# Transposing the second layer's attention weights on two 64-row tiles

## What was changed

Layer 1 now uses layer 0's function for the transposes: for each of the eight 128-column blocks of `T`, two transposes of 64 query rows each, one on the upper and one on the lower 64 rows of the array, into two banks. A bank then holds 64 queries by all keys, where it held 128 queries by half of the keys, and the copies write `PT` accordingly, in eight runs of 64 elements. All waits on the banks stand ahead of the first transpose of a step. Layer 1's scores stay as they are, on 96 rows of the array.

```diff
-        def pt_half(l, i, part):
+        def pt_half(i, part):
             dst, src = PT[:, pt_slot(i), :, :], ps[:, t_bank(i, part), :]
-            if l == 0:
-                return dst[:, :, part * 64:part * 64 + 64], src.rearrange("p (k q) -> p k q", k=QT)
-            return dst[:, part * 4:part * 4 + 4, :], src.rearrange("p (k q) -> p k q", k=4)
+            return dst[:, :, part * 64:part * 64 + 64], src.rearrange("p (k q) -> p k q", k=QT)
...
-            def turn_step(b, i):
+            def turn_step(b, l, i):
                 for part in range(2):
                     if 2 * i + part < 3:
-                        pe.wait_ge(proj_done, b * 2 * PROJ + 1 + last_in_bank(0, PROJ, t_bank(i, part)))
+                        pe.wait_ge(proj_done, b * 2 * PROJ + l * PROJ + 1 + last_in_bank(l, PROJ, t_bank(i, part)))
                 if i >= 2:
-                    wait_evac_b(pe, b, 0, i - 1, acts_b(0, i - 2))
+                    wait_evac_b(pe, b, l, i - 1, acts_b(l, i - 2))
                 if i >= 1:
-                    pe.wait_ge(pt_evacA, b * NSTEP + i)
-                wait_alone(pe, exp_ready, b * NSTEP + i + 1)
+                    pe.wait_ge(pt_evacA, b * NSTEP + STEP0[l] + i)
+                wait_alone(pe, exp_ready, b * NSTEP + STEP0[l] + i + 1)
                 for k in range(QT):
                     for j in range(2):
                         at = slice(64 * j, 64 * j + 64)
                         mm = pe.transpose(ps[:, t_bank(i, j), k * 64:(k + 1) * 64],
-                                          t_slot(0, i)[at, k * P:(k + 1) * P], ident[at, at])
+                                          t_slot(l, i)[at, k * P:(k + 1) * P], ident[at, at])
                         if k == QT - 1:
                             mm.then_inc(pt_ready, 1)
...
-                        if l == 0 and 0 <= i < n:
-                            turn_step(b, i)
-                        if l == 1 and 0 <= i < n:
-                            pe.wait_ge(exp_ready, b * NSTEP + STEP0[l] + i + 1)
-                            for part in range(2):
-                                if 2 * i + part < 3:
-                                    pe.wait_ge(proj_done, b * 2 * PROJ + l * PROJ + 1 + last_in_bank(l, PROJ, t_bank(i, part)))
-                                if part == 0 and i >= 2:
-                                    wait_evac_b(pe, b, l, i - 1, acts_b(l, i - 2))
-                                if part == 1 and i >= 1:
-                                    pe.wait_ge(pt_evacA, b * NSTEP + STEP0[l] + i)
-                                for k in range(4):
-                                    kk = part * 4 + k
-                                    mm = pe.transpose(ps[:, t_bank(i, part), k * P:(k + 1) * P],
-                                                      t_slot(l, i)[:, kk * P:(kk + 1) * P], ident[:])
-                                mm.then_inc(pt_ready, 1)
+                        if 0 <= i < n:
+                            turn_step(b, l, i)
```

More of the change, by code:

```diff
@@ L901, in _ @@
                                     wait_stacks(act, b, l, KT - 1, q)
-                            nc.scalar.copy(*pt_half(l, i, 0)).then_inc(pt_evacA, 1)
+                            nc.scalar.copy(*pt_half(i, 0)).then_inc(pt_evacA, 1)
                             if acts_b(l, i):
                                 act.wait_ge(pt_ready, b * 2 * NSTEP + 2 * (STEP0[l] + i) + 2)
-                                nc.scalar.copy(*pt_half(l, i, 1)).then_inc(pt_evacB[1], 1)
+                                nc.scalar.copy(*pt_half(i, 1)).then_inc(pt_evacB[1], 1)
                         for s in exps_at(l, i):
@@ L1035, in _ @@
                                     wait_stacks(dve, b, l, KT - 1, q)
-                            nc.vector.tensor_copy(*pt_half(l, i, 1)).then_inc(pt_evacB[0], 1)
+                            nc.vector.tensor_copy(*pt_half(i, 1)).then_inc(pt_evacB[0], 1)
                         if i == n:
```

## What the kernel has to compute

```python
# second layer, the part that the change touches
scores = jnp.einsum('bhqd,bhkd->bhqk', q, k) / jnp.sqrt(HD)
scores = scores + beta * adj_e
scores = jnp.where(adj_e > 0, scores, -9e15)
probs = jax.nn.softmax(scores, axis=-1)
out = jnp.einsum('bhqk,bhkd->bhqd', probs, v)
...
x = _layernorm(x + _L0_gnn_ref(x, adj, ...))
x = _layernorm(x + _L1_gnn_ref(x, adj, ...))
```

## The kernel as it stood

| what | value |
|---|---|
| time, median of 3 runs | 4567.58 us (4563.65 to 4568.02) |
| the profiled execution | 4567.72 us, its span 4565.3 us |
| granted TensorE clock, mean | 0.992 of full speed |
| TensorE matmul busy | 4338.0 us (95%) |
| TensorE weight load busy | 3832.5 us (84%) |
| ScalarE busy | 3150.0 us (69%) |
| VectorE busy | 3068.9 us (67%) |
| GpSimd busy | 1134.0 us (25%) |

### Profiler output for the unedited kernel

How to read it: one execution, slowest core, us unless ns; L and a number is a source line. 1 busy time by engine, 2 the same in 40 slices (tenths; PEclk the granted TensorE clock), 3 DMA queues, 4 the chain that set the end, 5 groups by cost and what they waited for, 6 DMA issues and landing times.

```text
span 4565.3 us, 133191 instructions
## 1 busy us (share of the span) xinstructions
PE 4338.0 (95%) x48396; PEld 3832.5 (84%) x48396; DVE 3068.9 (67%) x5896; ACT 3150.0 (69%) x5901; POOL 1134.0 (25%) x1206
## 2 busy tenths in 40 slices
PE   1999999999999999999999999999999999999998
PEld 1888888888898788987889878898788987888877
DVE  2664976559764697646966479664796647956488
ACT  2763877649685496855968469683696837967388
POOL 1022420224202342023410234102431024310243
PEclk9999999999999999999999999999999999999999
DMA  7132221331212312123120231212312203123031
GB/s 285 50 128 50 53 67 41 124 69 39 78 30 119 72 39 74 30 118 77 41 73 26 118 77 44 74 47 92 85 45 70 97 38 92 48 61 133 17 77 61
DMA packets 112178, 337.74 MB, mean 74 GB/s; under 512 B 20416, under 2 KB 43584, under 8 KB 107968
## 3 DMA queue, kind: packets, MB, share of 16 engines
q1 hardware_dynamic: 101424, 305.66, 20.8%
q0 software_dynamic: 10128, 23.62, 2.4%
HBM read 236.01 MB, written 30.28 MB: 58 GB/s over the span
## 4 chain that ended last, share of the span: by engine, by line
issue 46%; PE 38%; POOL 8%; DMA 2%; ACT 2%; DVE 2%; SPq 1%; POOLq 0%; DVEq 0%; ACTq 0%
PE ps L1219 16%; PE ps L1260 8%; PE ps L1129 8%; POOL stat L536 2%; PE ps L1070 2%; PE ps L1071 2%; PE ps L1072 2%; DMA arena<-stg 1%; POOL O L781 1%; POOL X L770 1%; POOL X L777 1%; POOL stat L534 1%; SPq L413 1%; ACT arena L423 1%; DMA O<-in_L_gnn_w 1%
## 5 line engine op out<-in xcount | busy, mean ns | idle before, releaser
L910 ACT ACTIVATE T<-T,nmax 128x1024 f32<-128x1024 f32 x1264 | 1458.6, 1158 | 82.3 <-DVE nmax L1022 82.3
L1022 DVE CUSTOM_DVE_ANT_0 T<-ps,A 128x1024 f32<-128x1024 f32 x1184 | 1413.1, 1220 | 136.4 <-PE ps L1149 136.4
L902 ACT COPY PT<-ps 128x512 f32<-128x512 f32 x1280 | 746.4, 584 | 200.9 <-PE ps L1178 124.7
L1260 PE MATMUL ps<-PT,V 128*48 128x128 f32 (+1 forms) x20480 | 875.5, 274 | 0.0
L1260 PEld LDWEIGHTS ps<-PT,V 128*48 128x48 f32 (+1 forms) x20480 | 758.6, 115 | 84.7 <-issue 67.9
L1219 PE MATMUL ps<-ident,T 128*128 128x128 f32 x6016 | 794.2, 275 | 5.5 <-ACT PT L902 5.4
L1219 PEld LDWEIGHTS ps<-ident,T 128*128 128x128 f32 x6016 | 689.0, 141 | 121.8 <-issue 39.1
L534 POOL TENSOR_TENSOR stat<-stat,small 128x1 f32<-128x1 f32 x256 | 68.3, 267 | 2470.1 <-ACT V L918 1861.0
L1036 DVE COPY PT<-ps 128x512 f32<-128x512 f32 x832 | 571.8, 687 | 115.8 <-PE ps L1219 107.9
L1129 PE MATMUL ps<-arena 96*128 96x512 f32 x1536 | 556.8, 444 | 19.3 <-DVE nmax L1022 17.8
L1149 PE MATMUL ps<-arena 48*128 48x512 f32 x3072 | 450.3, 413 | 3.3 <-issue 3.3
(11 more groups left out here) (116 smaller groups left out, 7071.4 us busy)
## 6 DMA issues: line engine op xcount, KB each, us to landing
arena<-split_ff SPq DMA_DIRECT2D x96, 768.0 KB, 15.2
A<-in_adj SPq DMA_DIRECT2D x120, 512.0 KB, 3.7
wqk<-split_qk SPq DMA_DIRECT2D x100, 384.0 KB, 5.2
wv<-split_v SPq DMA_DIRECT2D x17, 1152.0 KB, 7.4
arena<-stg SPq DMA_DIRECT2D x120, 128.0 KB, 5.8
X<-in_x SPq DMA_DIRECT2D x72, 192.0 KB, 4.3
out<-O SPq DMA_DIRECT2D x64, 192.0 KB, 1.9
arena<-stg SPq DMA_DIRECT2D x160, 64.0 KB, 3.3
```

The lines of the kernel that those rows point to most:

```text
L902: nc.scalar.copy(*pt_half(l, i, 0)).then_inc(pt_evacA, 1)
L910: nc.scalar.activation(t_slot(l, s), t_slot(l, s), ACT.Exp, bias=nmax[:, t, h:h + 1], scale=-1.0, accum_out=rsum[:, t, h:h + 1]).then_inc( ...
L1022: nc.vector.tensor_tensor_reduce(t_slot(l, s).rearrange("p (a n) -> p a n", a=2), ps[:, 2 * (s % 2):2 * (s % 2) + 2, :], adj_rows(l, t).re ...
L1260: mm = pe.matmul(ps[j * vc:j * vc + HD[l], 7, 0:P], V[:, k, v_cols(l, s2 % HEADS[l])], PT[:, pt_slot(s2), k, :], start=(k == 0), stop=(k = ...
```

## Forecast, written ahead of the run

It took ScalarE to set the pace in layer 1's attention; a bare round trip adds 0.42 us 192 times, about +81 us, taken as +75 us since part may be shorter: 4643 us, range 4600 to 4668 us.

## Timing with the edit

Change in run time: +2.7%.

The changed kernel takes 4691.55 us (4682.78 to 4695.43, four runs) against 4566.4 us: 1.0272 times as long, 95% interval 1.0254 to 1.029. Slower was forecast, by 75 us; it came to 125 us, outside the range.

A forecast was written before the change was run, and what follows sets the result against it.

The forecast's parts named there:

- a round trip: Layer 1, between ScalarE's copies of steps 4m+2 and 4m+3: 0.59 us copy, about 0.15 us semaphores, 0.75 us transposes to next copy.
- Cheaper transposes are worth nothing beyond ScalarE's wait.: Layer 1's transposes: halves load in 0.57 us against 1.02 us, but can save at most ScalarE's wait, 58 us.
- The copy keeps its price in the new layout.: ScalarE's copies of the transposes: 587 ns in the first layer's layout against 581 ns.
- The trip takes 1.49 us from copy to copy.: ScalarE, copy of step 4m+2 to copy of step 4m+3: 1.49 us instead of 1.07 us.
- The 0.15 us for the semaphores: Between the end of ScalarE's copy and the next transposes' first weight load: about 0.15 us, an estimate.
- The other three steps cover the trip.: Other three steps of each group in layer 1: an exponential or two between copies covers the trip, so no added time.
- So +0.42 us in each of 24 groups of 8 batches, 192 times: about +81 us.: Layer 1's four-step groups: the longer way from copy to copy adds 0.42 us each, about +81 us in all.
- The rival, a wait that vanishes and 4510 us: Layer 1: halves return before ScalarE ends the OT copy, time falls by 58 us to 4510 us; chance of faster 0.09.

## Looking back

### Why the prediction was right on the main mechanism and wrong on the sum

The prediction said that ScalarE paces layer 1 and that the change lays a round trip bare on it. That is the main cause of the measured outcome, and it is shown. The change fills both banks of a step together. So no transpose of the last step in a group of four may start before ScalarE has emptied the first bank of the step ahead of it. ScalarE then has nothing but a 0.29 us copy to do, and its idle time there goes from 0.31 to 0.65 us. A group goes from 7.521 to 7.859 us, 65 us over 192 groups. With whole transposes and only the waits moved ahead, the group took 7.806 us and the kernel 4658.14 us, so the order does most of it without the tiles. What is left of the group fits the order of the halves: the copy follows the first weight load by 0.75 us where sixteen halves must all be done, and by 0.70 us where the first half by keys is done earlier.

- *Cheaper transposes are worth nothing beyond ScalarE's wait.* Right: with the waits ahead, paired halves load in 0.60 us and whole ones in 0.85 us or more, and the group is no shorter with halves (7.859 against 7.806 us). In the changed kernel transposes behind scores start 0.07 us after ScalarE's copy ends, so that copy sets their start. The price of going from scores on 96 rows to transposes on 64 shows where the copy's wait is late: eight upper halves, then the wait, then eight lower ones. There TensorE loads nothing for 0.36 us behind each step's scores and the group takes 8.380 us; with scores over 64 rows it takes 7.700 us. The Trainium skill, "TensorEngine Tiling (Array Packing)", section Key Properties, says that changing the tiling mode drains the engine. The trace with the late wait agrees: the transposes' weights load at 586.03 us, 0.36 us behind the scores' loads, when the scores run until 586.10 us.
- *The copy keeps its price in the new layout.* Right: 581 ns before and after.
- *The trip takes 1.49 us from copy to copy.* Near: 1.41 us. The 0.15 us for the semaphores was an estimate that no row gave; it measured 0.07 us.
- *The other three steps cover the trip.* Right: their copies follow ScalarE's previous work without a wait.
- *"So +0.42 us in each of 24 groups of 8 batches, 192 times: about +81 us."* This step failed, twice. The term was 65 us (0.34 us a group). And it was taken for the whole sum, when two more terms stood outside the steady groups, which the prediction put at nothing without a reason:
  - Half clock at the start of layer 1. All six kernels with half transposes stay at a granted clock of 0.5 for 17.1 or 20.5 us there in each batch. The kernel before stays there for 6.8 us (10.2 us in one batch), and the one with whole transposes and early waits for 6.8 us in six batches and not at all in two. The first 16 steps cost 35.7 us more over the eight batches; less the trip's share (four groups, 8 x 4 x 0.338 = 11 us) that leaves 25 us. That the clock costs time there is shown inside one execution: with whole transposes and early waits the layer's first four steps take 8.8 to 9.0 us in the batches with the spell, 7.5 and 7.7 us in the two without. That it makes the whole 25 us is worked out, and why half transposes prolong the spell stays open.
  - The branch back. It took 0.36 to 0.47 us in six of seven batches and takes 2.5 to 4.2 us now, and what follows runs at half clock at first: 31.7 us from layer 1 to the next batch in sum, 18.8 us of them the branch itself. With whole transposes, early waits and 191 more instructions in TensorE's loop (13086 against 12895 in a pass; the change has 14622) it was 31.4 us. With half transposes and the late wait the branch was slow too (2.5 to 4.0 us). So neither the tiles nor the early wait is needed for it; all slow kernels have the longer program in common. What in the program decides it was not found: moving the loop's end by 63 instructions and adding 287 left the branch at 2.3 us or more.

65 + 25 + 32 is 122 of the 125 us. The rival, a wait that vanishes and 4510 us, fell: no variant tried has a group below 7.521 us.

On the branch, the Trainium skill, "Runtime: NRT & Kernel Launch", section Instruction fetch mechanics, says that a taken branch to a target outside of the buffered pages forces a fetch of that page first. The trace agrees for the kernel after: a 16 KB block of instructions starts to land at 1244.70 us, behind the branch's begin at 1244.27 us, and the branch ends at 1247.08 us; in the kernel before a block was fetched at 1209.60 us, ahead of the branch at 1214.48 us. That the block holds the branch's target is not shown by the trace.

### What to carry to other kernels

When halves of a result change from one after the other to both together, each buffer's wait moves to the earliest use of any: look for the place where the copying engine has nothing else to do between two such copies, and price copy, semaphores and refill there as one chain. A change to the matrix engine's instructions in a loop can also act where it wasn't aimed, here for 57 of 125 us: give the layer's start (clock) and the branch back (instruction fetch) terms of their own in the sum, even as a range. And where scores on 96 rows stood next to transposes on 64, their overlap was gone (0.36 us a step with the late wait), which can eat what the smaller tiles save.

### What the runs showed of the hardware that was not expected

- Pairs matter: sixteen 64-row transposes take 0.60 us of weight loads with upper and lower rows in turn, 0.88 us with eight of each in a row; eight whole ones take 0.86 us or 1.02 us.
- Whole transposes load 0.04 us behind the loads of scores on 96 rows, beside the running scores; 64-row transposes load 0.36 us behind them, even where no copy is waited for.
- With half transposes TensorE stayed at the lower clock level for 17.1 or 20.5 us behind a 1.9 us wait, with whole ones for 6.8 us in most batches. In the stretch of 35 us its matmuls were busy for 31.0 us with half ones and for 32.0 us with whole ones.
- The same branch takes 0.36 us or up to 4.2 us. It ends 2.3 to 2.8 us after a block of instructions starts to land, and the larger number comes with the lower clock for the work behind it.
